# Routing of token block 0 moved to pairs 46 to 62, expert blocks unrolled, and the drain between the stages reordered

## The edit

Block 0's routing starts at pair 46 instead of 56 and is keyed by (pair, slot); it works in buffers that are dead by then. The logits of block 0 go through the bank `ps_turn` in place of `ps_proj`. Its sigmoid is written as exp on ACT, then add and reciprocal on DVE. From pair 46 POOL makes each low half in one instruction of 512 columns instead of two of 256. The expert blocks are written out on ACT, DVE and POOL, and on PE and SP, instead of a loop over pairs of blocks, and `LOOP_END` goes from 52 to 44. The four best groups are found with `max` and `match_replace` instead of a comparison of all pairs of groups with a triangular mask. Tiles take other banks, `gate_up(0, 0, 0)` moves into pair 63, and the tails are placed anew.

```diff
-FIRST, LOOP_END = 12, 52
-ROUTE_0 = 56
-DVE_0 = {0: (1,), 1: (2,), 2: (3,), 9: (7,), 10: (8,), 15: (12,), 21: (16,), 22: (17,), 23: (18, 19), 24: (20, 21),
-         25: (22, 23), 26: (24,), 27: (25,), 28: (26,), 29: (27,), 30: (28,)}
-POOL_0 = {0: (1,), 2: (2,), 3: (3,), 7: (6,), 10: (8,), 20: (14,)}
-PE_0 = {15: (8,), 19: (11,), 31: (27,)}
+FIRST, LOOP_END = 12, 44
+ROUTE_0 = 46
+LOGITS_AT = 57
+DVE_0 = {(46, 3): (1,), (47, 3): (2,), (48, 3): (3,), (52, 3): (7,), (53, 3): (8,), (56, 1): (12,), (57, 3): (15,),
+         (58, 3): (16,), (59, 2): (17,), (59, 3): (18, 19), (60, 2): (20,), (60, 3): (21,), (61, 0): (23, 24),
+         (61, 1): (25,), (61, 2): (26,), (61, 3): (27, 28)}
+POOL_0 = {(47, 3): (2,), (49, 0): (3,), (50, 3): (5,), (51, 3): (6,), (54, 0): (8,), (58, 0): (14,)}
+PE_0 = {(56, 0): (8,), (57, 0): (11,), (62, 1): (27,)}
...
-DVE_N = {1: (1,), 2: (2,), 3: (3,), 8: (7,), 9: (8,), 15: (12,), 19: (16,), 20: (17,), 21: (18, 19), 22: (20, 21),
-         23: (22, 23), 24: (24,), 25: (25,), 26: (26,), 27: (27,), 28: (28,)}
+DVE_N = {1: (1,), 2: (2,), 3: (3,), 9: (7,), 10: (8,), 15: (12,), 19: (16,), 20: (17,), 21: (18, 19), 22: (20,),
+         23: (21,), 24: (23, 24), 25: (25,), 26: (26,), 27: (27, 28)}
...
-PE_TAIL_UP = {2: ((64, 0),), 3: ((64, 1),), 4: ((64, 2), (64, 3))}
+PE_TAIL_UP = {2: ((64, 0), (64, 1)), 3: ((64, 2), (64, 3))}
-ACT_TAIL = {2: ((64, 0),), 4: ((65, 0),)}
-DVE_TAIL = {2: ((64, 1),), 3: ((64, 3),), 4: ((65, 0), (65, 1)), 6: ((66, 0),), 9: ((67, 0),)}
+ACT_TAIL = {4: ((65, 0),)}
+DVE_TAIL = {1: ((64, 1),), 2: ((64, 3),), 4: ((65, 0), (65, 1)), 8: ((66, 0),), 11: ((67, 0),)}
...
-        ps_gate = [ps8[0], ps8[1], ps8[4]]
-        ps_up = [ps8[2], ps8[6], ps8[5]]
+        ps_gate = [ps8[4], ps8[0], ps8[1]]
+        ps_up = [ps8[5], ps8[2], ps8[6]]
...
-            return ps_proj if isinstance(m, int) and m == 0 else ps_turn
+            return ps_turn
...
-            run(0, 0, False)
-            with eng.Fori(0, B // 2 - 1) as i:
-                run(i * 2 + 1, 1, False)
-                run(i * 2 + 2, 0, False)
-            run(B - 1, 1, True)
+            for n in range(B):
+                run(n, n % 2, n == B - 1)
...
-                        for q in (slice(0, S // 2), slice(S // 2, S)):
+                        for q in ((slice(0, S),) if isinstance(p, int) and p >= ROUTE_0 else (slice(0, S // 2), slice(S // 2, S))):
...
+                    if m == 0:
+                        nc.scalar.activation(scores(m), rows, ACT.Exp, scale=-1.0).then_inc(logit_exp, 1)
+                    else:
+                        nc.scalar.activation(scores(m), rows, ACT.Sigmoid).then_inc(sigm, 1)
...
                 if k == 20:
+                    for t in range(QT):
+                        own(nc.vector.max(first[:, t, :], groups[:, t, :]))
                     settled()
-                    own(nc.vector.tensor_tensor(pairs4, other, mine, ALU.is_gt))
-                    own(nc.vector.tensor_tensor(pairs3, other, mine, ALU.is_ge))
+                    own(nc.vector.memset(first[:, :, TOPG:], 3.0e38))
+                    settled()
                 if k == 21:
+                    for t in range(QT):
+                        own(nc.vector.match_replace(left[:, t, :], first[:, t, :], groups[:, t, :], -3.0e38))
                     settled()
-                    then(nc.vector.tensor_tensor(taken, taken, all_tiles(tri), ALU.mult))
-                    own(nc.vector.tensor_tensor(work3, work3, work4, ALU.max))
-                if k == 22:
-                    settled()
-                    then(nc.vector.tensor_reduce(rank, work3.rearrange("p (n h) -> p n h", h=G), AX.X, ALU.add))
-                    own(nc.vector.tensor_scalar(rank, rank, float(TOPG) - 0.5, None, ALU.is_lt))
+                    own(nc.vector.tensor_scalar(rank, rank, -2.0e38, None, ALU.is_lt))
...
                     if s == 2 and valid(p, 1):
                         wait(pe, y_added, p - 4 + 1)
                         pe.wait_ge(negmax_done, p + 1 + 1)
+                        if p == LOGITS_AT - 1:
+                            pe.wait_ge(tr_c_lo, 1)
+                        if p == LOGITS_AT:
+                            pe.wait_ge(logit_exp, 1)
+                        if p == PAIRS - 2:
+                            pe.wait_ge(coef_sb, 1)
...
+                    if (p, s) == (PAIRS - 1, 1):
+                        pe.wait_ge(w_split, 1)
+                        pe.wait_ge(max_done, 4 * PAIRS)
+                        gate_up(0, 0, 0)
...
-            for k in range(5):
-                if k == 1:
-                    pe.wait_ge(coef_sb, 1)
+            for k in range(1, 5):
+                if k == 2:
+                    pe.wait_ge(v_lo_done, PAIRS)
                 gate_up(0, 0, k)
```

More of the change, by code:

```diff
@@ L47 @@
 ST_FREE = (-1, 0, -2, 1, 2, 3, 4, 5)
-FIRST, LOOP_END = 12, 52
-ROUTE_0 = 56
-DVE_0 = {0: (1,), 1: (2,), 2: (3,), 9: (7,), 10: (8,), 15: (12,), 21: (16,), 22: (17,), 23: (18, 19), 24: (20, 21),
-         25: (22, 23), 26: (24,), 27: (25,), 28: (26,), 29: (27,), 30: (28,)}
-POOL_0 = {0: (1,), 2: (2,), 3: (3,), 7: (6,), 10: (8,), 20: (14,)}
-ACT_0 = {5: (4,), 6: (5,), 12: (9,), 13: (10,), 15: (11,), 19: (14,), 31: (30,)}
-PE_0 = {15: (8,), 19: (11,), 31: (27,)}
-DVE_N = {1: (1,), 2: (2,), 3: (3,), 8: (7,), 9: (8,), 15: (12,), 19: (16,), 20: (17,), 21: (18, 19), 22: (20, 21),
-         23: (22, 23), 24: (24,), 25: (25,), 26: (26,), 27: (27,), 28: (28,)}
-POOL_N = {3: (3,), 5: (2,), 6: (6,), 9: (8,), 17: (14,)}
-ACT_N = {5: (4,), 6: (5,), 11: (9,), 12: (10,), 14: (11,), 17: (14,), 30: (30,)}
-PE_N = {11: (8,), 14: (11,), 27: (27,)}
-PE_TAIL_UP = {2: ((64, 0),), 3: ((64, 1),), 4: ((64, 2), (64, 3))}
+FIRST, LOOP_END = 12, 44
[5 more added lines that the diff above has]
+POOL_0 = {(47, 3): (2,), (49, 0): (3,), (50, 3): (5,), (51, 3): (6,), (54, 0): (8,), (58, 0): (14,)}
+ACT_0 = {(50, 0): (4,), (50, 1): (5,), (55, 0): (9,), (55, 1): (10,), (56, 1): (11,), (57, 1): (14,), (62, 1): (30,)}
+PE_0 = {(56, 0): (8,), (57, 0): (11,), (62, 1): (27,)}
+DVE_N = {1: (1,), 2: (2,), 3: (3,), 9: (7,), 10: (8,), 15: (12,), 19: (16,), 20: (17,), 21: (18, 19), 22: (20,),
+         23: (21,), 24: (23, 24), 25: (25,), 26: (26,), 27: (27, 28)}
+POOL_N = {3: (3,), 4: (2,), 6: (5,), 7: (6,), 10: (8,), 17: (14,)}
+ACT_N = {5: (4,), 6: (5,), 12: (9,), 13: (10,), 15: (11,), 18: (14,), 32: (30,)}
+PE_N = {11: (8,), 13: (11,), 27: (27,)}
+PE_TAIL_UP = {2: ((64, 0), (64, 1)), 3: ((64, 2), (64, 3))}
 PE_TAIL = {3: ((65, 3),), 6: ((66, 3),)}
-ACT_TAIL = {2: ((64, 0),), 4: ((65, 0),)}
-DVE_TAIL = {2: ((64, 1),), 3: ((64, 3),), 4: ((65, 0), (65, 1)), 6: ((66, 0),), 9: ((67, 0),)}
+ACT_TAIL = {4: ((65, 0),)}
+DVE_TAIL = {1: ((64, 1),), 2: ((64, 3),), 4: ((65, 0), (65, 1)), 8: ((66, 0),), 11: ((67, 0),)}
 def layer(nc, x, Wq, bq, Wk, bk, Wv, bv, Wo, bo, gamma, beta, router_w, e_bias,
@@ L142, in layer @@
         half_pow_a = take(NT)
+        bn_at = top[0]
+        bn = take(QT * 6).rearrange("p (t d) -> p t d", t=QT)
+        total, share = (take(QT, bn_at + i * QT) for i in range(2))
+        mean_var = take(QT * 2).rearrange("p (t d) -> p t d", t=QT)
+        veps, rstd, nmean, shift = (take(QT) for _ in range(4))
         def tiles4(ap):
@@ L149, in layer @@
         top[0] = xT_hi_at
-        xin, x2 = [tiles4(take(S))], [tiles4(take(S))]
+        xin = [tiles4(take(S))]
         ya = tiles4(take(S))
-        bn, mean_var = tiles4(take(QT * 6)), tiles4(take(QT * 2))
-        veps, rstd, total, share, nmean, shift = (take(QT) for _ in range(6))
-        tri = take(G * G)
+        x2 = [tiles4(take(S))]
         assert top[0] <= xT_hi_at + dead
@@ L159, in layer @@
         coef_rows = [take(S)[0:E, :]]
-        scores = tiles4(take(QT * E))
+        scores_n = take(QT * E)
         assert top[0] <= xT_lo_at + dead
         top[0] = wqkv_at
-        work1, work2, work3, work4 = (take(QT * E) for _ in range(4))
-        sfc = tiles4(take(QT * E))
+        work_n = [take(QT * E) for _ in range(4)]
+        sfc_n = take(QT * E)
         assert top[0] <= wqkv_at + 4 * (H * K // 2)
@@ L250, in layer @@
         logits = sem("logits")
+        logit_exp = sem("logit_exp")
+        logit_sum = sem("logit_sum")
         sigm = sem("sigm")
@@ L258, in layer @@
         coef_in = [sem(f"coef_in{i}") for i in range(4)]
-        tri_done = sem("tri_done")
         g_ps = sem("g_ps")
@@ L273, in bank_c, with halves, work, sfc @@
         def bank_c(m):
-            return ps_proj if isinstance(m, int) and m == 0 else ps_turn
+            return ps_turn
+        def halves(ap):
+            rows = ap.rearrange("p t d -> p (t d)")
+            return [rows[:, i * QT * E:(i + 1) * QT * E] for i in range(2)]
+        work_0 = halves(xn[:, 0:QT, :]) + halves(ya)
+        def work(m):
+            return work_0 if m == 0 else work_n
+        def sfc(m):
+            return tiles4(halves(xf)[0] if m == 0 else sfc_n)
+        def scores(m):
```

(100 more changed lines are left out.)

## The program it belongs to

```python
x = x + _attn(_layernorm(x), Wq, bq, Wk, bk, Wv, bv, Wo, bo, gamma, beta)
x = x + _ffn(_layernorm(x), router_w, e_bias, Wg, Wu, Wd, SWg, SWu, SWd)

def _route(x, router_w, e_bias):                     # T = 4096 tokens, E = 64
    scores = sigmoid(x @ router_w.T)
    sfc = scores + e_bias[None, :]
    group_scores = top_k(sfc.reshape(T, 8, 8), 2)[0].sum(-1)
    _, gidx = top_k(group_scores, 4)                 # 4 of 8 groups stay
    masked = jnp.where(smask > 0, sfc, 0.0)
    _, topk_idx = top_k(masked, 8)                   # 8 of the experts left
    w = jnp.take_along_axis(scores, topk_idx, axis=1)
    return topk_idx, w / (w.sum(-1, keepdims=True) + 1e-20) * 2.5

coef = zeros((T, E)).at[arange(T)[:, None], topk_idx].add(topk_w)
h = silu(einsum('th,ehi->tei', x, Wg)) * einsum('th,ehi->tei', x, Wu) * coef[:, :, None]
out = einsum('tei,eih->th', h, Wd) + silu(x @ SWg) * (x @ SWu) @ SWd
```

## The kernel as it stood

| | before |
|---|---|
| median of 3 executions | 1355.73 us |
| profiled execution, its own time | 1352.37 us |
| its span | 1350.6 us |
| PE busy | 1274.2 us (94%) |
| DVE busy | 1078.9 us (80%) |
| ACT busy | 873.1 us (65%) |
| POOL busy | 1071.5 us (79%) |

### Its profile

The page is one execution under the profiler, slowest core; times in us unless marked ns, Lnnn a source line. Parts: engine busy times, 40 slices in busy tenths (PEclk is TensorE's granted clock), DMA queues, the critical chain, the costliest instruction groups (busy, mean ns, idle before and its releaser), DMA issues. The chain is left out here.

```text
span 1350.6 us, 35916 instructions
## 1 busy us (share of the span) xinstructions
PE 1274.2 (94%) x12473; PEld 725.9 (54%) x12473; DVE 1078.9 (80%) x1898; ACT 873.1 (65%) x1588; POOL 1071.5 (79%) x1705
## 2 busy tenths in 40 slices
PE   3999999999999999999979889999999998999998
PEld 1566666666666666666646544444444443444443
DVE  6788888888888888888867778788877877787875
ACT  4687776666666666666657546666656565756554
POOL 1899999999999999999888766767667675867665
PEclk9999999999999999999999999999999999999999
DMA  7344444444544444544443143444343434334343
GB/s 190 78 107 102 107 101 108 101 106 101 109 102 107 102 109 101 107 101 111 98 96 88 52 125 113 139 117 138 122 137 117 134 127 121 129 120 144 101 156 91
DMA packets 196061, 152.38 MB, mean 113 GB/s; under 512 B 105744, under 2 KB 153168, under 8 KB 195920
## 3 DMA queue, kind: packets, MB, share of 16 engines
q1 hardware_dynamic: 195920, 150.50, 43.0%
HBM read 80.16 MB, written 3.15 MB: 62 GB/s over the span
## 5 line engine op out<-in xcount | busy, mean ns | idle before, releaser
L1063 PE MATMUL bank<-arena 128*128 128x65 f16 (+4 forms) x12344 | 1263.4, 264 | 64.2 <-DVE arena L1033 19.3
L1063 PEld LDWEIGHTS bank<-arena 128*128 128x128 f16 (+2 forms) x12344 | 711.3, 98 | 606.8 <-DVE arena L1033 42.8
L516 POOL TENSOR_TENSOR arena<-arena 128x256 f16<-128x256 f32 x1024 | 620.8, 639 | 59.9 <-ACT arena L671 59.5
L552 POOL TENSOR_TENSOR arena<-arena 128x256 f16<-128x256 f32 x528 | 344.9, 680 | 157.1 <-ACT arena L717 152.3
L969 DVE TENSOR_REDUCE arena<-bank 128x2 f32<-128x1024 f32 x256 | 311.5, 1217 | 56.5 <-PE bank L1063 55.3
L671 ACT ACTIVATE arena<-bank 128x512 f32<-128x512 f32 x512 | 275.9, 593 | 71.1 <-PE bank L1063 71.1
L717 ACT ACTIVATE arena<-arena 128x512 f16<-128x512 f32 x264 | 164.4, 623 | 161.7 <-DVE arena L1033 157.9
L1033 DVE TENSOR_TENSOR arena<-arena,bank 128x512 f32<-128x512 f32 x264 | 181.8, 689 | 59.1 <-ACT bank L712 35.2
L1025 DVE TENSOR_TENSOR arena<-arena,bank 128x512 f32<-128x512 f32 x256 | 175.0, 684 | 50.1 <-PE bank L1063 23.5
L712 ACT ACTIVATE bank<-bank 128x512 f32<-128x512 f32 x264 | 153.1, 580 | 45.3 <-PE bank L1063 44.8
L660 ACT ACTIVATE arena<-bank,arena 128x512 f16<-128x512 f32 x128 | 87.9, 687 | 121.7 <-PE bank L1063 121.7
(11 more groups left out here) (101 smaller groups left out, 368.4 us busy)
## 6 DMA issues: line engine op xcount, KB each, us to landing
arena<-coef_rows SPq DMA_DIRECT2D x512, 128.0 KB, 2.9
arena<-arena SPq DMA_DIRECT2D x384, 128.0 KB, 2.5
arena<-in_L_attn_x SPq DMA_DIRECT2D x9, 256.0 KB, 3.9
arena<-in_L_ffn_Wg SPq DMA_DIRECT2D x32, 64.0 KB, 2.2
arena<-in_L_ffn_Wu SPq DMA_DIRECT2D x32, 64.0 KB, 2.2
arena<-in_L_ffn_Wd SPq DMA_DIRECT2D x32, 64.0 KB, 2.1
arena<-arena SPq DMA_TRANSPOSE x128, 2.5
out<-arena SPq DMA_DIRECT2D x8, 256.0 KB, 3.0
```

The costliest lines, as they stand in the source:

```text
L516: last = pool.tensor_tensor(num_lo[:, u % 2, s, h, q], num[:, u % 2, s, h, q], num_hi[:, u % 2, s, h, q, 1], ALU.subtract)
L552: last = pool.tensor_tensor(hid_lo[:, r, at], hid[:, r, at], hid_hi[:, r, at], ALU.subtract)
L1063: return nc.tensor.matmul(out_, lhsT, rhs, start=start, stop=stop, skip_group_check=True)
```

## Forecast, written ahead of the run

PE was taken to bound the kernel. From 1355.7 us, 12 us came off for the stretch before the blocks (13 idle plus 2 clock less 3 new waits) and 3 us in the blocks: 1340.7, predicted 1341 us, range 1331 to 1352.

## On the chip

The kernel now needs 1.6% less time.

| | before | after |
|---|---|---|
| median of 4 executions each, same chip | 1354.47 us | 1333.27 us |
| profiled execution's span | 1350.6 us | 1331.7 us |
| PE busy | 1274.2 us | 1266.0 us |
| POOL busy | 1071.5 us | 1045.4 us |

The ratio is 0.9844, with a 95% interval of 0.9825 to 0.9863: about 21 us faster. The forecast was 1341 us, 1331 to 1352.

What follows compares the result with a forecast made beforehand.

Steps and rivals of the forecast that it cites:

- PE's idle time between 660 and 800 us: Six windows where block 0's routing meets the last eight pairs and attention drains: 21.8 us idle; 60% (13 us) to be won.
- The 5.9 us of lost clock: Estimated PE rate lost in four of six windows from 660 to 800 us, granted clock 0.90 to 0.93; 2 us expected back.
- the last 4.55 us: PE idle in the last window before 800 us; first tile inside pair 63 and early coefficients should take most of it.
- the routing pieces spread over the pairs are mostly hidden: From pair 46, about one routing step per pair; each delays the pipeline by less than its buffers cover, mostly.
- the three new waits: PE waiting on the shared turning bank in pairs 56, 57 and 62; 3 us subtracted from the gain.
- The way to the other side: Steady pairs: about 20 routing pieces each stop PE about 1 us, drain keeps 11 us idle; 9 us slower, 1365 us; slower 0.08.
- writing out the loops counts as nothing: Expert blocks: writing out the loops was counted as no gain.
- respacing and the choice of groups return 3 us: Expert blocks: PE waits 12.0 us on DVE's last product between routing steps; a quarter, 3 us, may return.

## Afterwards

### Why the prediction was right, and which terms were mis-sized

The main cause of the 21 us (1354.47 to 1333.27 us) is the removal of two waits on order before the expert blocks, a stretch in which the change gains 15.5 us in the trace and the old kernel with those two waits removed gains 11.8 us, and the writing out of the expert blocks, 8.1 us when done alone. In the kernel before, POOL stood 4.19 us at an addition whose x had been asked for too late, and coefficients stood in the DMA queue behind transposes that were not ready, for which DVE waited 9.6 us. In the changed kernel POOL waits for no load there, and DVE waits 2.1 us for coefficients. With only the addition moved, the old kernel became 4.9 us faster, with only the two transposes moved 5.2 us, with only the blocks written out 8.1 us, and with all three 21.6 us (1352.78 to 1331.23 us), without any routing moved to earlier pairs. That is a ratio of 0.9839 beside the 0.9844 of the whole change. The two are equal by luck: against the old kernel with all three, the change gains another 3.7 us before the blocks and 8.4 us in them, and loses 13.8 us by one late copy, all in the traces.

**That PE's idle time between 660 and 800 us was the thing to win** held. PE's idle time there fell from 22.1 to 9.1 us, and from pair 1 to block 0's logits transposes the change gains 15.5 us, of 27.7 us of idle time and lost clock; 12 us had been forecast. The place was right and the term 3.5 us too small. The 5.9 us of lost clock in the 27.7 had been reckoned over whole windows, idle time included; over PE's busy time the same four windows give an estimated 4.7 us.

**That the first tile and the coefficients come earlier and take most of the last 4.55 us** held, but the whole drain, from pair 63 to block 0's logits, gave 10.1 us. A large part of its wait lay in the queue: with only the last two transposes put behind the eight coefficient loads of four more tiles, 5.2 us came back. The change makes the same move.

**That the routing pieces spread over the pairs are mostly hidden** held roughly. From pair 46 to 57 they cost 3.9 us, with periods of up to 12.1 us instead of 11.1 to 11.3. Of the three new waits, put at 3 us, the trace shows one, 0.8 us. DVE's crowd did not vanish: the period from pair 60 to 61 is 15.8 us, with DVE busy 9.38 of 10 us. The way to the other side, in which every piece stops PE by its own length and costs 20 us in all, did not come.

**That writing out the loops counts as nothing** was the step that failed. Written out alone, the blocks made the old kernel 8.1 us faster (ratio 0.9932). An interval with a turn of the loop took 1.7 to 2.4 us more than its neighbours. That was visible in the trace of before, but blocks were never compared with each other.

**That respacing and the choice of groups return 3 us, a quarter of PE's 12 us of waits for DVE,** came near the total in the blocks but not by that way. The waits for DVE fell by 1.3 us only, and all waits of PE in the blocks stayed where they were (21.6 and 22.0 us). The respacing lost time: the new tables copy the coefficients out two tiles later, which adds 2.03 us to a way through HBM on which each block's start hangs; putting that one entry back took the changed kernel to a ratio of 0.9736, 15 us faster than it is. From block 0's logits to the last sum the change gains 4.9 us, and the traces add that up: writing out the blocks gives 9.8 us (as measured in the old kernel), the late copy takes 13.8 us, and the 8.9 us left over come from what else differs in the blocks, in likelihood the choice of groups most of all, which no run changed alone. That the sum of these lies near the forecast 3 us is luck.

So the total came out inside the range, 8 us below the forecast of 1341 us, with the place of the largest term right, one term left out and one whose parts cancelled by luck.

Behind some stops of PE its granted clock is lower: before the change the mean was 0.91 in the 20 us behind a window with 4.2 us of idle time, 0.90 in 17 us that held 4.7 us of it, and 0.94 behind the turn of a loop; in the changed kernel it is 1.00 from 680 to 710 us, where only 0.3 us of idle time is left, and behind the turn once the blocks are written out. Not every stop does it: the changed kernel's stops of 1.9 us in each block leave the mean from 797 to 1317 us at 1.00. By the Trainium skill, "TensorE: Matmul & The Clock Gate", section "Loop structure matters more than you think", whether matmuls stay warm is decided by the loop nest, which either leaves them back to back or puts a long wait between them. The case agrees in the direction: PE was idle 2.4 of 23 us around the turn, at 0.98 and then 0.94, and 1.0 of 23 us written out, at 1.00.

### What to carry to other kernels

On an engine or queue that works in order, ask of each wait what stands behind it: a load asked for too late, or a transfer queued behind one that is not ready, costs its wait to all that follows, and moving two lines gave 11.8 of the 15.5 us that the whole change gained before the blocks. Compare equal blocks of a loop with each other; the interval that was 2 us longer every second time was here the loop itself. When steps are respaced, follow the last one of the chain, above all through HBM, and see whether the next block's first instruction waits for it.

### What the runs showed of the hardware

- An interval with a turn of the loop over blocks took 1.7 to 2.4 us more than its neighbours, with PE's wait at the turn at 1.98 us (0.60 written out) and PE at a clock of 0.94 in the next 22 us (1.00 written out). Single DVE instructions in the looped blocks stood 0.19 us before they started, 61 times and 11.9 us in all; written out, almost none did. The Trainium skill, "Advanced Engine Details and Errata", section "Control Flow Timing", gives a compare-and-branch about 108 ns. The measured boundary is some twenty times that, but it holds more than a branch, and no row here shows the branch alone.
- POOL was busy 1.03 us for each low half of 512 columns in one instruction, and 1.21 us for two instructions of 256: 0.18 us less for the same columns, 144 times. POOL's busy time fell by 26 us in all; what that alone is worth was not tried.
- Of a copy that came 2.03 us later, ahead of a store to HBM and the loads from it, hardly anything was absorbed on the way: each of the seven blocks behind such a copy took 1.7 to 2.3 us longer, 13.8 us in all.
